# A graph network kernel: all scatters of edge rows with 128 rows, one register load a bucket and three target ranges in the build of the edge counts, its weighted sums on GpSimd and ScalarE

### What does this kernel compute?

```python
src = randint(0, 6250); dst = (6250 * uniform() ** 2).astype(int32)
order = argsort(dst); src, dst = src[order], dst[order]
# layer 0, two times:
agg = segment_sum(norm[:, None] * x[src], dst, num_segments=n)
# layer 1: hyperedges are the targets below M = 2500 (higher ones count as the last)
d_v = segment_sum(hyperedge_weight[he_idx], node_idx, num_segments=num_nodes)   # node_idx = src, he_idx = dst
d_v = clip(d_v, 1.0, None); d_v_inv_sqrt = d_v ** (-0.5)
he_feat = segment_sum(x_prime[node_idx], he_idx, num_segments=num_he)
# layers 2 and 3: sums over the edges of a source
```

### What was edited?

**The scatters.** `rank` no longer starts at 0 but at a row of its own beyond the table for each column (`DUMP`, 784 rows more in `bucketed_edges`), so the padding of partition 127 has somewhere to go. All 784 scatters use 128 rows, in one loop. SP's loads keep their two loops, with 128 and 127 partitions.

```diff
+PARTS = ((0, 1), (1, 3), (3, 5))
+NR = len(PARTS)
+WB = KB * max(b - a for a, b in PARTS)
+DUMP = BT * P
...
-            step(V.memset(m.rank[:, :], 0.0))
+            step(V.tensor_scalar(m.rank[:, :], m.tF[:, 0:NT], float(DUMP), None, ALU.add))
...
-            for first, end, n in ((0, SPLIT, P), (SPLIT, NI, P - 1)):
-                with pool.Fori(first, end) as i:
...
-                            nc.gpsimd.indirect_dma_start(a.bucketed, bass.IndirectOffsetOnAxis(m.idx[0:n, k:k + 1], 0),
-                                                         m.erow[0:n, k, :], None).then_inc(S["scattered"][k], 16)
+            with pool.Fori(0, NI) as i:
...
+                        nc.gpsimd.indirect_dma_start(a.bucketed, bass.IndirectOffsetOnAxis(m.idx[:, k:k + 1], 0),
+                                                     m.erow[:, k, :], None).then_inc(S["scattered"][k], 16)
```

```diff
-            for q in range(NK + 1):
-                least, most = (q * KB, (q + 1) * KB) if q < NK else (0, M)
+            for q in range(NR + 1):
+                least, most = (PARTS[q][0] * KB, PARTS[q][1] * KB) if q < NR else (0, M)
```

```diff
-        def tiles(eng, b, k):
-            at = b * (3 * NK) + 3 * k
-            return [eng.value_load(m.startI[0:1, bass.ds(at + c, 1)], min_val=least, max_val=most)
-                    for c, least, most in ((0, 0, BT - 1), (1, 1, BT // 2 + 1), (2, 0, NK * (BT + NB)))]
+        def lists(eng, engine, b):
+            got = nc.values_load_multi_w_load_instructions(m.startI[0:1, bass.ds(b * (3 * NR), 3 * NR)], engines=[engine])[1]
+            return [got[3 * k:3 * k + 3] for k in range(NR)]
...
         def _(pool):
-            nc.gpsimd.iota(iotaI, pattern=[[1, KB]], base=0, channel_multiplier=0).then_inc(S["iota"], 1)
+            nc.gpsimd.iota(iotaI, pattern=[[1, WB]], base=0, channel_multiplier=0).then_inc(S["iota"], 1)
+            def body(b, e, u):
+                hold(pool, S["emptied"], b * NK + 2 * NK)
+                hold(pool, S["weighed"], b + 2)
+                nc.gpsimd.tensor_tensor(product, rows[e], m.hwrow[:, :], ALU.mult).then_inc(S["multiplied"], 1)
+            walk(pool, body)
...
+            def add(b):
+                act.wait_ge(S["multiplied"], b + 3)
+                nc.scalar.activation(product, product, ACT.Identity, accum_out=m.dv[:, bass.ds(b, 1)]).then_inc(S["weighed"], 1)
...
-                    T.matmul(m.ps[:, k, :], m.zerob[:, :], zeros, start=False, stop=True).then_inc(S["summed"], 1)
+                            for k in range(k0, k1):
+                                last = T.matmul(m.ps[:, k, :], ohs[h], ohd[h][:, (k - k0) * KB:(k - k0 + 1) * KB], start=False, stop=False)
+                            last.then_inc(S["used"], 1)
+                    for k in range(k0, k1):
+                        T.matmul(m.ps[:, k, 0:1], m.zerob[:, :], m.zerob[:, 0:1], start=False, stop=True).then_inc(S["summed"], 1)
...
-                            V.tensor_scalar(ohd[h], iotaK, m.meta[:, bass.ds(t + h, 1), 1], -float(k * KB),
+                            V.tensor_scalar(ohd[h][:, 0:w], iotaK[:, 0:w], m.meta[:, bass.ds(t + h, 1), 1], -float(k0 * KB),
...
-            def late(b, e):
-                v.wait_ge(S["emptied"], b * NK + 2 * NK)
-                v.wait_ge(S["weighed"], b + 2)
-                V.scalar_tensor_tensor(product, rows[e], 1.0, m.hwrow[:, :], ALU.mult, ALU.mult,
-                                       accum_out=m.dv[:, bass.ds(b, 1)]).then_inc(S["weighed"], 1)
```

More of the change, by code:

```diff
@@ L977, in bucket_lists @@
     one, two = m.gather[:, 4 * BT:5 * BT], m.gather[:, 5 * BT:6 * BT]
[L978 to L981, removed]
+    first, past = m.lists[PB, 0:NR + 1], m.lists[PB, 6:7 + NR]
+    rowF = m.gather[0:1, 6 * BT:6 * BT + 3 * NB * NR]
+    three = rowF.rearrange("p (b k c) -> p b k c", k=NR, c=3)
+    pairs, ends = (m.gather[0:1, 7 * BT + j * NB * NR:7 * BT + (j + 1) * NB * NR] for j in range(2))
     halves = lambda t: t.rearrange("p (h t) -> p h t", h=2)
@@ L1045, in _ @@
             pe.wait_ge(S["listed"], 1)
-            for q in range(NK):
+            for q in range(NR):
                 for j, t in enumerate((first, past)):
-                    at = (j * NK + q) * NB
+                    at = (j * NR + q) * NB
                     T.matmul(m.ps[0:1, 5, at:at + NB], t[:, q:q + 1], m.ident[PB, PB], start=True, stop=True).then_inc(S["rows"], 1)
@@ L1114, in body @@
             def body(b, e, u):
-                for k in range(NK):
-                    pe.wait_ge(S["emptied"], b * NK + k + 1)
-                    T.matmul(m.ps[:, k, :], m.zerob[:, :], zeros, start=True, stop=False)
-                    lo, n, before = tiles(pe, b, k)
+                at = lists(pe, mybir.EngineType.PE, b)
+                for r, (k0, k1) in enumerate(PARTS):
+                    for k in range(k0, k1):
+                        pe.wait_ge(S["emptied"], b * NK + k + 1)
+                        T.matmul(m.ps[:, k, :], m.zerob[:, :], zeros, start=True, stop=False)
+                    n, before = at[r][1], bounded(pe, at[r][2])
                     with pe.Fori(0, n) as j:
@@ L1122, in body @@
                             pe.wait_ge(S["ready"], c + (h + 1))
-                            T.matmul(m.ps[:, k, :], ohs[h], ohd[h], start=False, stop=False).then_inc(S["used"], 1)
-                    T.matmul(m.ps[:, k, :], m.zerob[:, :], zeros, start=False, stop=True).then_inc(S["summed"], 1)
+                            for k in range(k0, k1):
+                                last = T.matmul(m.ps[:, k, :], ohs[h], ohd[h][:, (k - k0) * KB:(k - k0 + 1) * KB], start=False, stop=False)
+                            last.then_inc(S["used"], 1)
+                    for k in range(k0, k1):
+                        T.matmul(m.ps[:, k, 0:1], m.zerob[:, :], m.zerob[:, 0:1], start=False, stop=True).then_inc(S["summed"], 1)
             walk(pe, body)
@@ L1137, in body @@
             def body(b, e, u):
-                for k in range(NK):
-                    lo, n, before = tiles(v, b, k)
+                at = lists(v, mybir.EngineType.DVE, b)
+                for r, (k0, k1) in enumerate(PARTS):
+                    w = (k1 - k0) * KB
+                    lo, n, before = at[r][0], at[r][1], bounded(v, at[r][2])
                     with v.Fori(0, n) as j:
```

62 lines of the change are left out of this document (31 added, 31 removed).

### What did one profiled run look like?

How to read it: one execution, slowest core, us unless ns; L and a number is a source line. 1 busy time by engine, 2 the same in 40 slices (tenths; PEclk the granted TensorE clock), 3 DMA queues, 4 the chain that set the end, 5 groups by cost and what they waited for, 6 DMA issues and landing times. The chain is left out here.

```text
span 9104.7 us, 106728 instructions
## 1 busy us (share of the span) xinstructions
PE 4203.5 (46%) x16636; PEld 2719.2 (30%) x16676; DVE 3508.0 (39%) x11583; ACT 1185.2 (13%) x4245; POOL 4035.3 (44%) x3613
## 2 busy tenths in 40 slices
PE   2413351000355555575766655543333335666665
PEld 1213351000011111243433333322322225566654
DVE  5862252000444444312122211133333355656666
ACT  0000000000011111000001000010000024444443
POOL 0026678888000000264650266646666625555551
PEclk9999999999655555697878755555555558888787
DMA  9201123334511111363635411111111123333332
GB/s 135 39 19 44 45 33 26 26 26 24 23 46 46 46 46 46 114 214 130 220 129 180 151 46 44 46 42 44 43 43 44 43 48 92 94 92 96 94 94 43
DMA packets 711539, 650.22 MB, mean 71 GB/s; under 512 B 535448, under 2 KB 604041, under 8 KB 692422
## 3 DMA queue, kind: packets, MB, share of 16 engines
q1 hardware_dynamic: 543542, 379.54, 15.7%
q0 software_dynamic: 167808, 268.93, 13.6%
q10 hardware_dynamic: 144, 1.28, 0.0%
HBM read 502.61 MB, written 144.17 MB: 71 GB/s over the span
## 5 line engine op out<-in xcount | busy, mean ns | idle before, releaser
L765 POOL DMA_INDIRECT bucketed_edges<-edge_rows,idx x784 | 1329.4, 1696 | 926.5 <-issue 846.6
L473 POOL DMA_INDIRECT gathered<-node_table,idx x576 | 544.8, 946 | 1736.4 <-ACT idx L464 1563.7
L1290 POOL DMA_INDIRECT gathered<-node_table_xq,idx x832 | 796.3, 957 | 773.2 <-PE ps L1391 234.9
L354 POOL DMA_INDIRECT gathered<-node_table,idx x816 | 773.1, 947 | 507.8 <-ACT idx L345 267.7
L369 PE MATMUL ps<-onehots,gathered 128*128 128x128 f32 x1632 | 428.8, 442 | 865.6 <-DVE agg L397 664.4
L1123 PE MATMUL ps<-onehots 128*128 128x512 bf16 x827 | 502.8, 608 | 654.5 <-DVE onehots L1147 654.2
L611 POOL DMA_INDIRECT gathered<-node_table,idx x588 | 556.1, 946 | 336.1 <-issue 171.6
L423 PE MATMUL ps<-gathered,junk 128*128 128x512 f32 x1182 | 617.6, 631 | 125.8 <-DMA gathered<-edge_counts 125.0
L626 PE MATMUL ps<-onehots,gathered 128*128 128x128 f32 x1176 | 467.3, 501 | 414.4 <-DMA gathered<-node_table,idx 403.5
L369 PEld LDWEIGHTS ps<-onehots,gathered 128*128 128x128 f32 x1632 | 364.7, 327 | 929.6 <-issue 857.1
L796 PE MATMUL ps<-gathered 128*128 128x49 f32 x1568 | 354.2, 415 | 471.5 <-DVE gathered L783 353.9
(11 more groups left out here) (368 smaller groups left out, 7788.7 us busy)
## 6 DMA issues: line engine op xcount, KB each, us to landing
gathered<-edge_counts SPq DMA_DIRECT2D x99, 1280.0 KB
edge_counts<-gathered SPq DMA_DIRECT2D x49, 1280.0 KB
gathered<-node_table,idx POOLq DMA_INDIRECT x1980
bucketed_edges<-edge_rows SPq DMA_DIRECT2D x52, 544.0 KB
edge_rows<-bucketed_edges SPq DMA_DIRECT2D x208, 128.0 KB
gathered<-edge_counts SPq DMA_DIRECT2D x48, 512.0 KB
side_rows<-edge_counts SPq DMA_DIRECT2D x48, 512.0 KB
edge_rows<-in_edge_attr_dram SPq DMA_DIRECT2D x108, 128.0 KB
```

The lines of the kernel that those rows point to most:

```text
L354: nc.gpsimd.indirect_dma_start(g[:, k, :], None, table, bass.IndirectOffsetOnAxis(m.idx[:, k:k + 1], 0)).then_inc(S["landed"][k], 16)
L473: nc.gpsimd.indirect_dma_start(g[:, k, :], None, a.table, bass.IndirectOffsetOnAxis(m.idx[:, k:k + 1], 0)).then_inc(S["landed"][k], 16)
L765: nc.gpsimd.indirect_dma_start(a.bucketed, bass.IndirectOffsetOnAxis(m.idx[0:n, k:k + 1], 0), m.erow[0:n, k, :], None).then_inc(S["scatter ...
L1290: nc.gpsimd.indirect_dma_start(g[:, k, :], None, a.table2, bass.IndirectOffsetOnAxis(m.idx[:, k:k + 1], 0)).then_inc(S["landed"][s], 16)
```

### What were the times without the change?

| | |
|---|---|
| time, median of 3 runs | 9091.78 us (9080.48 to 9095.52) |
| the profiled execution | 9106.45 us, of it 9104.7 us span |
| busy PE, DVE, ACT, POOL | 46%, 39%, 13%, 44% |
| mean granted TensorE clock | 0.734 of full speed |

### What was expected?

POOL alone was taken to bound the second scatter stretch, DVE's chain the build. Gains of 301 (scatters), 23 (lists) and 331 (build), 655 us, left 8451 of 9106.45; less 15 over the median, 8440 us, range 8210 to 8580.

### Faster or slower?

Faster: a run takes 6.6% less time than it did.

The changed kernel takes **8500.1 us** (median of 8 runs, 8480.19 to 8510.65), the kernel before beside it 9102.49 us: a ratio of **0.9338**, 95% interval 0.9325 to 0.9352. The forecast was 8440 us with a range of 8210 to 8580: inside the range, 60 us too low. The profiled execution took 8490.62 us, of it 8488.8 us span.

What follows compares the result with a forecast made beforehand.

Steps and rivals of the forecast that it cites:

- The scatters: Second scatter stretch: loads of 127 rows, 8.0 us each, become the bound; 709 us against 1010, 301 us gained.
- The build: Stage that builds the counts: pairs, lists, register loads, POOL's product and ends take 1050 us against 1381, 331 us gained.
- hidden loads: Rival, second scatter stretch: 127 rows go over several engines, loads stay hidden; 8273 us, chance 0.07.
- slow loads: Rival: scatter loads stay at 9.7 us each and d is at its upper bound; 8637 us, chance 0.07.
- The lists: Lists phase on DVE: six rounds of 10.3 us become four, plus some 2 us; 23 us gained.
- The register load: Start of each bucket in the build: one load of nine values, 0.6 us a bucket, 29 us in all.
- POOL's product: Weighted sums in the build: a 5.4 us product holds DVE up, charged 4.5 us a bucket, 220 us.
- The first rival: Build: POOL's arithmetic doesn't hold DVE up, the product is free; build 830 us, time 8220, chance 0.14.
- the one from the memset: Length of POOL's product in the build, from a memset's 0.85 ns a column: taken as 5.4 us.
- All other steps: Build: 146 narrow pairs at 1.84 us, 215 wide at 2.17, 147 lists at 0.4; 269, 467 and 59 us.
- its risk: Build: a higher granted clock would make the forecast's wide pair too long, by up to 71 us.
- The slower rival: Build: a product of over 18 us makes POOL the bound, slower than before; about 9440 us, chance 0.02.

Runs made afterwards that it cites:

- run 1: Changed kernel with every attribute load of the scatter phase issued as two transfers, rows 0 to 111 and 112 to the last: 8383.71 us, ratio 0.9214.
- run 5: Kernel before with only the scatters of 128 rows in every turn: 8727.86 us beside 9040.45, ratio 0.9658.
- run 11: Changed kernel with a bucket's nine integers 16 places apart from the next bucket's, still one load of nine values: ratio 0.9293.
- run 3: Changed kernel with POOL multiplying 128 of the 2560 columns, all waits kept: 8255.23 us, ratio 0.9068.
- run 9: Changed kernel with a POOL memset of the 128x2560 product in place of the multiply, all waits kept, weighted sums left out: ratio 0.9181.
- run 12: Changed kernel with five ranges of 512 columns, 15 values a load, and a bucket's integers 16 places apart: ratio 0.9461.
- run 4: Changed kernel with three single register loads ahead of each of the three lists, in place of one of nine values a bucket: 8687.26 us, ratio 0.9548.
- run 2: Changed kernel with the weighted sum back on DVE in one instruction, POOL and ScalarE free of it: 8251.84 us, ratio 0.9071.
- run 6: Changed kernel with five ranges of 512 columns, 15 values in the register load, all else kept: 8588.44 us, ratio 0.9509.
- run 7: Changed kernel with one register load of three values ahead of every list, in place of one of nine ahead of the bucket: 8461.19 us, ratio 0.9365.

### Why the prediction came out 60 us low

**Where the 60 us are.** The terms gave 655 us and the span lost 616: 39 us. The build is 34 of them and the phases that no edit touches 9; the scatters gave 3 more than forecast. The forecast also took off 11 us for the median of three runs; the profiled execution of the changed kernel lies 9.5 us below its own median, not above: together 60.

**The scatters: right.** 301 us forecast, 304 measured; 8.0 us a load taken, 7.88 read, one packet behind the other as on a single DMA engine (at most two under way at once, up to 26 in run 1), and hidden no longer. The first run shows the cause, the fifth that nothing else belongs to it. The rivals with hidden loads (24.4 us a turn at once) and slow loads (9.7 us a load) fall. By the rule that the forecast cited (the Trainium skill, DMA: Bandwidth & Descriptors, the section on why a DMA increments its semaphore by 16) 127 rows get one engine, 112 get 16 and 15 get 15. The 7.88 us a load, and the 143 us that came back, agree.

**The lists: right.** 23 us forecast and measured.

**The build: the mechanism right, its sizes off in both directions.** 331 us forecast, 297 measured. To see which, I took the 360 steps from one pair to the next out of the changed kernel's timeline (starts of s): 264 within a bucket take 548 us, 48 from one bucket to the next 204 us (4.26 each), 48 with POOL's product in them 316 us (6.59 each).

- *The register load is the step that failed.* The forecast gave a bucket's start 2.17 + 0.4 + 0.6 = 3.17 us; it takes 4.26, 52 us more in all. These 52 us lie in the 36 buckets with a long load, which start after 4.4 to 4.8 us; the twelve with a short one start after 3.18. "A load of sixteen 0.34" was read from a group of mixed sizes. Cut at the phases, the trace of before already showed it. Line L98 in the first phase after the build, where the loads have four values, and in the one with loads of sixteen:

```profile
L98 DVEq TENSOR_LOAD <-start_i x36: 340/351/374, 3799.6 to 4714.1; - x36
```

```profile
L98 DVEq TENSOR_LOAD <-start_i x51: 14/1098/1120, 6104.6 to 7341.7; - x51
```

Even 1.1 us would have been too little, because of buckets 9 places apart only every fourth starts at a multiple of four (run 11: 0.86 against 2.08). That can't be read from before, where every load of more than one value starts at a multiple of 4 or 16.

- *POOL's product* was charged 4.5 us a bucket, 220 us; it costs 240 (run 3). 5.4 us was taken for its length, 5.57 (the median) to 5.61 (the mean) read. Run 3 shortened it by 5.1 us and got 4.9 a bucket back, so hardly any of it is hidden, where the forecast had 0.9. The exclusion itself, which the forecast read from L783, holds for arithmetic (run 3) and for a memset (run 9). The first rival, 8220 us, falls: 8500 us. The forecast's estimate by the Trainium skill's GPSIMD Engine Reference, section 3.1 (the page's figure is for an addition of two inputs), 5.6 us, was nearer than the one from the memset. The Trainium skill, SBUF — State Buffer, section Who interferes with whom, states such an exclusion for VectorE's two-port modes and for the whole instruction; a d of 5.77 us beside a product of 5.57 agrees, but no run shows in which mode s and d go.

- *All other steps* take 38 us less than forecast. Without the product (run 3) the 360 steps are 834 us, of which 204 are bucket starts; the other 312 are 630 us, where 146 narrow pairs at 1.84, 166 wide at 2.17 and 98 lists at 0.4 would be 668. Two terms share this. A list's change costs 0.22 us from the narrow to the first wide list and 0.12 to the second, not 0.4: 22 us. A wide pair within a list takes 2.06 us in the mean and not 2.17: 19 us. Narrow pairs take back 3. Wide pairs come in two kinds, as in the changed kernel: there 56 of the 117 within a list take 1.7 to 1.9 us and most others 2.2 or 2.3, at a granted clock of 0.70. The forecast had named this as its risk, and it came in part.

52 + 20 − 38 is the 34 us by which the build was missed; that it stays so small is luck in part, as the errors had both signs.

**The slower rival** needed a product of over 18 us. It took 5.57.

**What the parts are worth.** Scatters 304 us; wide ranges 152 (run 12); the one register load 187 in the whole run and 212 in its stage (run 4); and the move of the weighted sum costs 248 in the whole run and 223 in its stage (run 2). These don't add up to 602, because 152 is what the ranges bring when a bucket's integers come in one short load. With single loads and the sum on DVE three ranges would take some 1299 − 223 = 1076 us in the build, an estimate from runs 4 and 2, where the kernel before takes 1384: 308 us. The short closing matmul is in that difference too; no run shows it by itself. The change as a whole gains 602 us with an edit in it that loses 223 to 248. The forecast charged 220 us for the product but did not say that the move was the loss; its own, 138 us of sums "most of it behind register loads", had the other side of that account.

### What carries over to other kernels?

Price an engine's new work by what it stops: a product of 5.6 us on an idle POOL took 5 us from DVE at every bucket, and the operation that it replaced was nearly free because it lay over a register load. When an engine gets faster, look at the transfer that its old pace hid, and count the DMA engines it really uses. Read a duration from a group of one size only, and lay out what registers are loaded from so that a load of many values starts at a multiple of four (16 was tried by itself, and four is read from the changed kernel's own loads).

### What did the runs show that was not expected?

- A register load's time hangs on where it starts, for nine and for fifteen values. On DVE nine values take 0.87 us at multiples of four and 2.08 to 2.11 elsewhere; fifteen take 1.56 to 1.57 (1.79 the first) and 5.44 to 5.64 (run 6); sixteen, in the kernel before, 1.10. Three values take about 0.76 wherever they start (run 7). PE's own loads of nine have the same pattern: 0.86 at multiples of four, and 2.2 to 2.4 elsewhere. Why isn't shown.
- The clock column of run 5 gives 1.00 for the build where the earlier trace rows gives 0.50, and the stage takes 1384 us in both. The 1.00 is no reading: the trace of run 5 has no clock record before 3500 us. The matmuls (L1123, first in the kernel before, then in run 5) take the same time:

```profile
L1123 PE MATMUL ps<-onehots x827: 606/607/610, 2411.9 to 3785.4; 128*128 128x512 bf16 x166
```

```profile
L1123 PE MATMUL ps<-onehots x862: 606/607/609, 2108.3 to 3482.0; 128*128 128x512 bf16 x173
```

So both builds went at the lower level. The durations of equal matmuls (607 ns at 0.50; in the changed kernel, at 0.70 in the mean, between 379 and 634) are the check on a clock that a table gives.
- The phases that no edit touches took 5228 to 5367 us over these runs, with the same instructions, and the kernel before itself 9033 to 9125 us on the chips used. Differences of stages were therefore read from the stage, and only ratios from the whole.
